# Perceiver block with experts on eight cores: an earlier split of the absorbed queries, shorter dummies, one token sum, a moved gate product

### Which function is being tuned?

```python
# x (4, 64, 256), ctx_1024 (4, 1024, 256)
x = x + cross_attention(layernorm(x), ctx_1024)      # 16 heads of 64
x = x + self_attention(layernorm(x))                 # 16 heads of 16, with a bias on the weights
x = x + ffn(layernorm(x))

def ffn(x):
    y = x + layernorm(causal_attention(x)) * g1 + b1n
    logits = y @ gate_W                              # 8 experts
    topv, topi = top_k(logits, 2)
    combine = sum(one_hot(topi) * softmax(topv))     # weight of each expert for each token
    h = relu(einsum('nd,edf->enf', y, W1) + b1)
    eo = einsum('enf,efd->end', h, W2) + b2
    moe = einsum('ne,end->nd', combine, eo)
    return y + layernorm(moe) * g2 + b2n
```

### What was edited?

On ScalarE and VectorE the split of the first absorbed query is written ahead of the split of the first two context parts, and TensorE gets two more dummies behind the landing of the context. In each self-attention two dummies of 512 columns become one of 256, twice. The gate product goes from between two `hidden` to between two `hidden_T`, into another bank (`CHOSEN`), and the wait behind it falls away. The scaled rows of the first expert set are added to those of the second on VectorE, and one token sum takes the place of two.

```diff
@@ -263,6 +263,7 @@
         QUERY_BANK = C[:, 0, :]
         ABSORBED = C[:, 1, :]
         ATTENDED = (C, A)
+        CHOSEN = A[:, 0, D:D + NE]
         OUT_BANK = C[:, 0, :]
         OUT_HALF = (OUT_BANK[0:NQ, 0:P], OUT_BANK[NQ:P, 0:P])
 
@@ -349,10 +350,12 @@
         def _(pe):
             mm = nc.tensor.matmul
 
-            def keep_warm(n, free):
+            def keep_warm(n, free, rest=0):
 
                 for _ in range(n):
                     mm(free, warm[:, 0:P], warm[:, 0:free.shape[1]], start=True, stop=True)
+                if rest > 0:
+                    mm(free[:, 0:rest], warm[:, 0:P], warm[:, 0:rest], start=True, stop=True)
 
             def passes3(dst, l_hi, l_lo, r_hi, r_lo, start, stop):
                 mm(dst, l_hi, r_hi, start=start, stop=False)
@@ -497,6 +500,8 @@
             absorb(0)
             absorb(1)
             keep_warm(3, B[:, 1, :])
+            pe.wait_ge(in_ctxT[0], 16)
+            keep_warm(2, B[:, 1, :])
             for half in range(2):
                 first_scores(0, half)
                 first_scores(1, half)
@@ -615,9 +620,9 @@
                 keep_warm((8, 15)[s], B[:, 1, :])
                 pe.wait_ge(xn_ok, s + 2)
                 transpose_rows((xn, xin)[s], NQ)
-                keep_warm(2, B[:, 1, :])
+                keep_warm(1, B[:, 1, :], BANK // 2)
                 projections(s)
-                keep_warm(2, B[:, 0, :])
+                keep_warm(1, B[:, 0, :], BANK // 2)
                 self_scores(s)
                 values(s)
                 keep_warm(4, B[:, 0, :])
@@ -663,7 +668,8 @@
             def gate_weights():
 
                 pe.wait_ge(cw_ok, 1)
-                mm(B[:, 1, 0:NE], const("tokenrep")[0:OWN, :], cw[:, :], start=True, stop=True).then_inc(cwx_mm, 1)
+                pe.wait_ge(hid_ok, 1)
+                mm(CHOSEN, const("tokenrep")[0:OWN, :], cw[:, :], start=True, stop=True).then_inc(cwx_mm, 1)
 
             for s in reversed(range(NSET)):
                 pe.wait_ge((mv_ok, vb_v)[s], (5, 2)[s])
@@ -682,22 +688,19 @@
             last.then_inc(lg_mm, 1)
             hidden(0, 0)
             hidden(0, 1)
-            gate_weights()
             hidden(1, 0)
             hidden_T(0, 0)
-            pe.wait_ge(cwcol_ok, 1)
+            gate_weights()
             hidden_T(0, 1)
             hidden(1, 1)
             expert_out(0, 0)
             expert_out(0, 1)
             hidden_T(1, 0)
             hidden_T(1, 1)
-            pe.wait_ge(eo_ok[0], 1)
-            mm(A[0:OWN, 0, 0:D], const("tokensel"), eo[:, 0, :], start=True, stop=False)
             expert_out(1, 0)
             expert_out(1, 1)
             pe.wait_ge(eo_ok[1], 1)
-            mm(A[0:OWN, 0, 0:D], const("tokensel"), eo[:, 1, :], start=False, stop=True).then_inc(moe_mm, 1)
+            mm(A[0:OWN, 0, 0:D], const("tokensel"), eo[:, 1, :], start=True, stop=True).then_inc(moe_mm, 1)
 
         @block.scalar
         def _(act):
@@ -754,9 +757,9 @@
             rows_T(0, NQ)
             act.wait_ge(qblk_zero, 1)
             queries(0)
+            split_query(0)
             split_ctxT(0)
             split_ctxT(1)
-            split_query(0)
             split_query(1)
             split_ctxT(2)
             split_ctxT(3)
@@ -804,7 +807,7 @@
             for s in range(NSET):
                 if s == 1:
                     act.wait_ge(eo_mm, 1)
-                    act.wait_ge(cwcol_ok, 2)
+                    act.wait_ge(cwcol_ok, 1)
                     copy(eo[:, 0, :], C[:, 0, 0:D], cwcol[:, 0:1]).then_inc(eo_ok[0], 1)
                 for h in range(2):
                     act.wait_ge(hT_mm, 2 * s + h + 1)
@@ -1007,16 +1010,17 @@
 
             hidden(0, 0)
             hidden(0, 1)
+            hidden(1, 0)
             dve.wait_ge(cwx_mm, 1)
-            link(nc.vector.tensor_tensor(cwm[:, :, :], B[:, 1, 0:NE].rearrange("p (s e) -> p s e", s=NSET),
+            link(nc.vector.tensor_tensor(cwm[:, :, :], CHOSEN.rearrange("p (s e) -> p s e", s=NSET),
                                          bc(const("expertmask"), 1, NSET), ALU.mult))
-            dve.sem_inc(cwcol_ok, 1)
             nc.vector.tensor_reduce(out=cwcol[:, :], in_=cwm[:, :, :], axis=AX_X, op=ALU.add).then_inc(cwcol_ok, 1)
-            hidden(1, 0)
             hidden(1, 1)
-            dve.wait_ge(cwcol_ok, 2)
+            dve.wait_ge(cwcol_ok, 1)
+            dve.wait_ge(eo_ok[0], 1)
             dve.wait_ge(eo_mm, 2)
-            nc.vector.tensor_scalar(eo[:, 1, :], C[:, 1, 0:D], cwcol[:, 1:2], None, ALU.mult).then_inc(eo_ok[1], 1)
+            nc.vector.scalar_tensor_tensor(out=eo[:, 1, :], in0=C[:, 1, 0:D], scalar=cwcol[:, 1:2], in1=eo[:, 0, :],
+                                           op0=ALU.mult, op1=ALU.add).then_inc(eo_ok[1], 1)
             dve.wait_ge(moe_mm, 1)
             statistics(A[0:OWN, 0, 0:D])
             dve.wait_ge(res_ok, 1)
```

### What does the profiler show before the change?

One profiled execution on the slowest core, in us unless ns is written; L12 is line 12 of the kernel. 1 busy time (PEld: TensorE's weight loads), 2 busy tenths in 40 slices (PEclk: granted clock), 3 DMA queues, 4 the chain that ended last, 5 costly groups with the idle time before them and its releaser, 6 DMA issues.

```text
span 124.0 us, 2315 instructions; the slowest of 8 cores (119.8 to 124.0 us)
## 1 busy us (share of the span) xinstructions
PE 113.0 (91%) x968; PEld 78.6 (63%) x968; DVE 47.8 (39%) x109; ACT 34.4 (28%) x75; POOL 27.2 (22%) x49
## 2 busy tenths in 40 slices
PE   5954998999999999999999988999999899999950
PEld 2332977889688888888788974567355223456710
DVE  0204544375958762223010014266435583120033
ACT  4006233467477652522001110140004000305000
POOL 6300001909699317000000002101300410000001
PEclk9999999999999999999999999999999998888887
DMA  1789999999600039899899979899999998200000
GB/s 31 136 157 393 324 308 255 246 435 357 209 17 0 0 87 275 262 306 343 275 285 328 254 306 291 259 317 291 273 246 263 428 349 259 85 0 0 5 0 11
DMA packets 4730, 26.86 MB, mean 217 GB/s; under 512 B 712, under 2 KB 1968, under 8 KB 3312
## 3 DMA queue, kind: packets, MB, share of 16 engines
q1 hardware_dynamic: 4720, 26.72, 71.0%
HBM read 26.68 MB, written 0.03 MB: 215 GB/s over the span
## 4 chain that ended last, share of the span: by engine, by line
PE 52%; issue 24%; DVE 8%; DMA 6%; POOL 4%; SPq 1%; ACT 1%; POOLq 0%; DVEq 0%
DMA ctxT_raw<-in_ctxT 6%; PE B L436 5%; PE A L408 5%; PE A L410 4%; PE A L409 4%; PE C L358 4%; PE C L359 4%; PE C L360 4%; PE A L358 3%; PE A L360 2%; PE A L359 2%; PE C L395 2%; PE C L483 2%; POOL rstd L1032 2%; PE B L355 2%
## 5 line engine op out<-in xcount | busy, mean ns | idle before, releaser
L1032 POOL TENSOR_TENSOR rstd<-mv,pw 64x1 f32<-64x1 f32 (+1 forms) x6 | 3.3, 544 | 65.7 <-DVE mv L833 38.9
L355 PE MATMUL B<-warm 128*128 128x512 bf16 x55 | 15.3, 411 | 1.3 <-POOL warm L1043 1.3
L1061 POOL TENSOR_SCALAR X<-X,rowinv 128x1024 f32<-128x1024 f32 x8 | 9.0, 1130 | 25.1 <-DVE rowinv L892 25.1
L886 DVE TENSOR_TENSOR PT_lo<-B,PT_hi 128x512 fp32r<-128x512 f32 x16 | 10.2, 681 | 7.1 <-ACT PT_hi L705 7.1
L876 DVE TENSOR_REDUCE negmax<-A 128x1 f32<-128x1024 f32 x8 | 9.7, 1218 | 6.0 <-PE A L410 6.0
L408 PE MATMUL A<-ctxT_hi,qp_hi 128*128 128x512 f32 x28 | 11.6, 414 | 0.3 <-DVE qp_lo L868 0.3
L410 PE MATMUL A<-ctxT_hi,qp_lo 128*128 128x512 f32 x28 | 11.0, 392 | 0.0
L409 PE MATMUL A<-ctxT_lo,qp_hi 128*128 128x512 f32 x28 | 11.0, 391 | 0.0
L705 ACT ACTIVATE PT_hi<-B 128x512 fp32r<-128x512 f32 x16 | 8.7, 598 | 7.5 <-PE B L436 7.5
L734 ACT ACTIVATE X<-A,negmax 128x1024 f32<-128x1024 f32 x8 | 9.0, 1120 | 4.1 <-DVE negmax L876 4.1
L355 PEld LDWEIGHTS B<-warm 128*128 128x128 bf16 x55 | 4.8, 104 | 7.5 <-issue 3.0
(11 more groups left out here) (149 smaller groups left out, 172.3 us busy)
## 6 DMA issues: line engine op xcount, KB each, us to landing
W<-in_W SPq DMA_DIRECT2D x8, 2048.0 KB, 17.7
self_w<-in_self_w SPq DMA_DIRECT2D x1, 1536.0 KB, 23.2
ctx_raw<-in_ctx SPq DMA_DIRECT2D x2, 512.0 KB, 13.5
Wv<-in_Wv SPq DMA_DIRECT2D x1, 1024.0 KB, 17.4
Wo<-in_Wo SPq DMA_DIRECT2D x1, 1024.0 KB, 19.2
b1bc<-in_b SPq DMA_DIRECT2D x8, 128.0 KB, 15.5
Wq<-in_Wq SPq DMA_DIRECT2D x2, 256.0 KB, 6.3
WkT<-in_WkT SPq DMA_DIRECT2D x2, 256.0 KB, 7.3
```

The lines of the kernel that those rows point to most:

```text
L355: mm(free, warm[:, 0:P], warm[:, 0:free.shape[1]], start=True, stop=True)
L886: nc.vector.tensor_tensor(PT_lo[g][:, w, r, :], B[:, b, :].rearrange("p (j n) -> p j n", n=P), f(PT_hi[g][:, w, r, :]), sub).then_inc(lo_o ...
```

### What were the times without the change?

| | before |
|---|---|
| median of 3 runs | 125.89 us (125.87 to 125.98) |
| profiled execution | 126.17 us; span of its slowest core (core 2) 124.0 us |
| spans of cores 0 to 7 | 121.6, 119.8, 124.0, 123.7, 123.5, 123.2, 123.5, 123.7 us |
| mean granted TensorE clock, cores 0 to 7 | 0.993, 0.991, 0.967, 0.955, 0.967, 0.967, 0.963, 0.967 |
| TensorE busy | 113.0 us (91%) |
| TensorE busy from 12.1 to 75.0 us | 61.9 of 62.9 us |
| core 2, granted clock to 103 us; from 103 to 119 us | 1.00; 0.81 to 0.82 |
| core 0, granted clock from 103 to 119 us | 1.00 |

### What happened to the run time?

New time over old: 0.9927, so faster.

| | before | changed |
|---|---|---|
| median, 36 runs of each side by side | 126.40 us | 125.38 us |
| ratio of the times, 95% interval | | 0.9927 (0.9906 to 0.9949) |
| profiled execution; span of its slowest core | 126.17; 124.0 us (core 2) | 125.04; 122.9 us (core 4) |
| spans of cores 0 to 7 | given above | 121.6, 122.6, 119.2, 121.2, 122.9, 122.4, 122.5, 121.7 us |
| mean granted clock, cores 0 to 7 | given above | 0.967, 0.969, 0.991, 0.984, 0.962, 0.965, 0.963, 0.966 |

The changed kernel is faster by 0.73% (0.51 to 0.94%). Of the 125.89 us of before that is 0.92 us, between 0.64 and 1.18.

A forecast was written before the change was run, and what follows sets the result against it. TensorE, busy 61.9 of the 62.9 us behind its first scores, was taken as the bound. Savings of 0.75 + 0.35 + 0.1 + 0.1 = 1.3 us gave 124.6 us, between 123.7 and 125.4.

The forecast's parts named there:

- The early split: First scores: query split during the context's landing starts them near 11.30 us, the second pair's near 12.1; 0.75 us lasts.
- The added dummies: TensorE behind the context's landing: the two added dummies lie in time still idle, no term in the sum.
- The shorter dummies: Self-attentions: projections could start 0.06 us after ScalarE's copy; about 0.1 us at each of four places, 0.35 us in all.
- The gate product: Expert stage: between transpositions of the same tile shape it costs a little less than between hidden products, 0.1 us saved.
- The first token sum: Before the last expert products: it fills a wait for hT, so removing it moves their start by under 0.1 us.
- The clock, named as the way to the other side: Late stages: a fall to 0.81 at 90 us already, not 103, costs 3.0 us more, about 127.6 us.

### Why the prediction had the sources right and the sum too large

**The main cause.** The kernel is 0.92 us faster (0.64 to 1.18 us) mainly because the first absorbed query is split while the context is still on its way. With that part alone the time from ScalarE's first split of a context part to the scores of the second context half fell from 4.69 us to between 3.95 and 4.00 us on six of eight cores, and what the scores gained reached the end: the store of the output came 0.70 us earlier when counted from that split (111.74 to 111.04 us, on cores with the lower clock), and 0.59 us earlier when counted from the landing of the context.

**The early split: right in its direction, and the step that failed in its size.** The forecast was that with the first query split while the context is on its way the first scores start near 11.30 us, the second pair's near 12.1, and that 0.75 us lasts and reaches the end nearly whole. In the profiled core of the changed kernel they started at 11.43 and 12.10, but what lasted was 0.57 us there, and 0.59 us from the landing to the store with that part alone. Two things were missing from the step.

The first is the next wait: once the scores run earlier, they reach the second part of the first context half before it is split. TensorE paused ahead of 13.01 us, VectorE had waited 0.23 us for ScalarE, and ScalarE began that part at 11.51, 0.12 us after its work before had ended at 11.39, because it landed only at 11.48. On other cores it is the second context half: with the early split alone one core waited 1.34 us for its landing and needed 4.36 us instead of 3.97.

The second is that the step was read from one core, where the context came last. On others the absorbed query comes last, and then the new order makes a context that has landed wait behind it. In the kernel before, the split began 0.02 us after the landing on every core. In the changed kernel it began 0.06, 0.18 and 0.71 us after it on three of eight cores, and in the five traces with the early split 0.04 to 0.71 us after it on 9 of 40. The worst is core 3 of the changed kernel, where the context landed at 10.39 us (timeline):

```profile
10.82 0.39 ACT L708 ACTIVATE qp_hi<-C 128x256 fp32r<-128x256 f32 x1 [2.20 <-PE C L398]
11.11 0.72 ACT L708 ACTIVATE ctxT_hi<-ctxT_raw 128x256 fp32r<-128x256 f32 x2
...
11.43 1.27 PE L356 MATMUL B<-warm 128*128 128x512 bf16 x5
...
12.35 0.47 PE L425 MATMUL A<-ctxT_hi,qp_hi 128*128 128x256 f32 x1
```

From the landing to the scores of the second context half this core took 5.01 us, where the kernel before takes 4.70 to 4.72 on six of eight cores, so by this comparison the gain was lost here and about 0.3 us more. The query was late because the products that absorb it ran at a granted clock of 0.50 and took 1.22 and 1.04 us, on the profiled core 0.71 and 0.61. The added dummies (products of zeros), forecast to lie in idle time, ran right up to the scores at 12.35 us on this core, with the first `ctxT_lo` done at 11.97.

**The shorter dummies: right size, wrong reading.** The forecast was 0.35 us at four places, bounded by the answer to ScalarE's copy; alone they gave 0.34 us. At the four places the next weight load came 0.15, 0.14, 0.15 and 0.20 us after the end of the copy before, and 0.11, 0.05, 0.05 and 0.09 us with the shorter dummies. But the change leaves one dummy of 512 columns and one of 256, 768 columns in place of 1024, where the text before the forecast had one of 256 alone. It makes no difference that the stage shows: with 256 columns alone the self-attentions take 82.82 us, as with 768.

**The gate product: a term of 0.1 us that came to nothing.** The forecast was that it costs a little less between transpositions than between hidden products. It saves nothing: from the first hidden product to the last hidden group it is 6.78 us before and 6.79 after, at full clock. In the profiled core the hidden products end 0.53 us sooner relative to their start, and the transpositions with the product between them take 0.52 us longer (1.72 instead of 1.20 us).

**The first token sum: right in its place, wrong in its effect.** The forecast was that the sum fills a wait for hT, so that removing it moves the expert products behind it by under 0.1 us. Their start moved by nothing (1.50 us after the transposition in either case). So the 0.1 us that the forecast counts for it did not come by that way. But on cores with the granted clock at 0.81 the stretch of the 64 products went from 4.79 to 4.60 us. With the sum alone put back into the changed kernel it was 4.78 us again, on all eight cores. At full clock it is 3.85 us with and without it.

**The clock, named as the way to the other side, did not act.** The fall to 0.81 came about 1 us earlier, as the expert stage did: the stretch of a microsecond in which the clock fell is 103 to 104 us before (0.84) and 102 to 103 after (0.83), and the first hidden product came at 98.98 and at 98.05. So no work was moved out of the slower stretch, and none into it.

**The sum.** Counted from the first context split, the parts measured on cores like the profiled ones are 0.70 + 0.34 + 0.00 + 0.19 = 1.23 us, and to the store it is 111.74 - 110.43 = 1.31 us. That this meets the forecast of 1.3 us is in part luck: the gate product gave 0.1 us less, the token sum 0.1 us more and by another way, and the count leaves out the time in which a landed context waits. From the landing the parts give 0.59 + 0.34 + 0.00 + 0.19 = 1.12 us. In the profiled pair, with 0.57 us for the first part, 124.0 fell to 122.9 us. The time of the slowest core fell by 0.92 us, and the whole of 1.3 us lies outside its interval. What is shown of the difference: cores that wait for the next landing lose 0.14 to 0.39 us of the early split's gain, cores whose query is late lose up to all of it, and the slowest of eight sets the time. How often such a core is the slowest was not measured, so the rest stays open.

### What carries over to other kernels?

When an engine's queue mixes work whose data is there with work whose data is still landing, put the first kind ahead, and then look for the next wait: the gain ends where the next landing or the next split binds. Check on every core which of the two is really there first, for where it is the other way round the new order makes landed data wait. Filling an idle slot is not free if the work behind it ends later for it, and taking a product out of one place into another is worth only the difference of what it costs at both. With eight cores whose data lands up to 4 us apart (8.65 to 12.76 us in the trace of the early split alone), judge such a change by stages measured from the landing itself, not from the first use of the data, and expect less of it in the time of the slowest core.

### What did the runs show of the hardware?

**Behind a wait the granted clock halved on some cores.** In the kernel with the experts' change alone, whose splits stand in the old order, core 5 shows this (stretches of the timeline; columns: length, then busy us of TensorE, weight loads, VectorE, ScalarE and GpSimd, then the granted clock, DMA share and GB/s), behind 2.68 us without work for TensorE:

```profile
12.10:13.00 0.90, 0.84 (x7) 0.84 (x8) 0.90 (x3) 0.77 (x3) 0.00 (x0) 1.00 1.06 421
13.00:14.00 1.00, 1.00 (x8) 1.00 (x7) 1.00 (x3) 0.50 (x1) 0.00 (x0) 0.53 1.07 401
14.00:15.00 1.00, 1.00 (x6) 1.00 (x6) 0.31 (x1) 0.00 (x0) 0.00 (x0) 0.50 1.03 281
15.00:16.00 1.00, 1.00 (x7) 1.00 (x6) 0.00 (x0) 0.00 (x0) 0.00 (x0) 0.50 0.71 213
16.00:17.00 1.00, 1.00 (x7) 0.95 (x7) 0.00 (x0) 0.00 (x0) 0.00 (x0) 0.76 1.02 320
```

Full speed at first, then 0.50, the lower level of 1.2 GHz, over the first scores. To the second half it is 6.19 us instead of 4.70, so 1.49 us lost. The same happened on core 0 of that kernel (2.68 us of wait) and on core 7 of the one with the shorter dummies alone (2.35 us), which was the slowest of its eight; behind the 1.74 us of wait in core 2 before, the clock stayed at 1.00. The Trainium skill, "TensorE: Matmul & The Clock Gate", section "What's actually happening", has the array at 1.2 GHz after idling and at 2.4 GHz after sustained work; the 0.50 agrees.

The length of the wait alone does not decide it. On core 3 of the kernel before the clock fell at 8.1 us behind 1.78 us without work, on core 3 of the changed kernel behind 1.68 us, on core 0 with the shorter dummies alone behind 1.62 us, and on core 6 with the early split alone behind two waits of 1.50 and 1.38 us; on core 6 of the changed kernel it stayed at 1.00 behind 2.08 us. Over the first scores it fell on one of the 40 cores in the five traces with the early split, the one whose context came at 12.78 us, and on three of 24 in the three traces without it. So the earlier start may also spare such cases; it is not part of the sums above, and too few cores were seen to count it.

**The clock of 0.81 came by pairs of cores.** In all eight traces cores 0 and 1, 2 and 3, 4 and 5, 6 and 7 were alike in the last stage: at 0.81 on both or at 1.00 on both, apart from the last microseconds. Before, cores 0 and 1 stayed at 1.00 and took 3.85 us for the last products, where cores 2 and 3 of the same die took 4.79. The Trainium skill, "TensorE: Matmul & The Clock Gate", section "Seeing it yourself", names a limiter that takes a whole die to 13/16, or 81.2%, once a third core of it runs dense products. The level agrees; the whole die does not, by which cores 0 and 1 too would have had 4.79 us. The measurement decides.

**At the same granted clock of 0.81, the same 64 products took 4.79 or 4.60 us,** depending on whether a token sum ran just ahead of them or TensorE had stood still for 0.25 us. They are no slower one by one: each four, one for each group of 32 columns, take 0.26 us in either case. With the sum ahead, the fourth of each four starts 0.18 to 0.20 us behind the other three and never catches up, and so the last product ends 0.17 us later. On core 0 before, at full clock and with the sum, the fourth starts 0.03 us behind in the first four, and the next four start within 0.01 us; the stretch is 3.85 us with and without the sum. Why the lag stays at 0.81 is open; the runs show only that the sum decides it.
